# A cross-attention stage and an expert layer built into one block, with softmax division moved to ScalarE

## The diff under test

Three things are done. The cross attention and the expert layer become one block: the expert layer's tokens are turned, its logits computed and its first gates begun inside the last slots, its tiles lie in places of the work area that are free by then, and its weights are sent for inside the cross attention. For self-attention slots VectorE only inverts the sums, and ScalarE multiplies the two halves of the probabilities by them; ScalarE also scales the inputs ahead of their rounding. VectorE's order in a slot is changed: the division of the slot before comes first, and the rounding of the contexts stands between the maxima and the sums of squares. On GpSimd the powers of the units stand between the two steps of the rounding. The expert layer of the second layer keeps its loads in another order, and its generators stop in one more place.

```diff
+        def normalise(slot):                          # ScalarE
+            act.wait_ge(rs_ready, of_kind(slot))
+            for t in range(NT):
+                cols = slice(t * S, (t + 1) * S)
+                last = nc.scalar.activation(pr[:, slot % 2, cols], pr[:, slot % 2, cols], ACT.Copy,
+                                            scale=rs[:, slot % 2, t:t + 1])
+            last.then_inc(pc_ready, 1)
...
+        def input_scaled(b, kind):                    # ScalarE
...
+            for c in range(HC):
+                last = nc.scalar.activation(yin[:, i % 2, c * S:(c + 1) * S], lnT[:, c, :], ACT.Copy,
+                                            scale=g.b_ins[:, j, c:c + 1])
+            last.then_inc(yin_ready, 1)
...
         for slot in range(FIRST, NSLOT + 3):          # ScalarE
             for n in left(slot):
                 leave(n)
...
             if 0 <= slot - 2 < NSLOT:
                 probs_turned(slot - 2)
+            if slot == NSLOT + 1:
+                next(ahead)
+            if 0 <= slot - 1 < NSLOT and tasks[(slot - 1) % NTASK][0] == "c":
+                normalise(slot - 1)
             for n in begun(slot):
                 if n in norm_of:
                     squares(n)
             if 0 <= slot < NSLOT:
                 probs(slot)
...
         def normalise(slot):                          # VectorE
             j = slot % 2
             dve.wait_ge(p_ready, slot + 1)
             if tasks[slot % NTASK][0] == "c":
-                rows, sums = pr[:, j, :].rearrange("p (t k) -> p t k", t=NT), rs[:, j, 0:NT]
+                nc.vector.reciprocal(rs[:, j, 0:NT], rs[:, j, 0:NT]).then_inc(rs_ready, 1)
+                return
...
         for slot in range(FIRST, NSLOT + 3):          # VectorE
             b, n = slot // NTASK, slot % NTASK
+            if 0 <= slot - 1 < NSLOT:
+                normalise(slot - 1)
             for u in begun(slot - 1):
                 if u in norm_of:
                     unit_normed(u)
             if 0 <= slot < NSLOT:
                 maxima(slot)
-            if 0 <= slot - 1 < NSLOT:
-                normalise(slot - 1)
-            for u in begun(slot):
-                if u in norm_of:
-                    unit(u)
             pair = pair_at(slot - 3)
             if pair is not None:
                 dve.wait_ge(yq_ready, pair + 1)
                 fp8_step(nc, after, ybf[:, pair % 2, :], mbf[:, pair % 2, :]).then_inc(ym_ready, 1)
+            for u in begun(slot):
+                if u in norm_of:
+                    unit(u)
+            if slot in (NSLOT + 1, NSLOT + 2):
+                next(ahead)
...
             if 0 <= slot - 1 < NSLOT:                 # TensorE, end of a slot
                 probs_turn(slot - 1)
+            if slot == NSLOT - 2:
+                pe.wait_ge(ring_out, len(units))
+                next(ahead)
+            elif slot == NSLOT:
+                next(ahead)
+            elif slot == NSLOT + 1:
+                next(ahead)
+            elif slot == NSLOT + 2:
+                pe.wait_ge(yq_ready, B * NPAIR)
+                next(ahead)
...
-        part(lambda: xattn0(nc, g, load_in_xattn0))
-        def expert_layer():
-            c, gates_used, _ = ffn(nc, g, "c_", 0)
+        def middle_stages():
+            b, load_blocks, used, normed = xattn0(nc, g)
+            c, gates_used, _ = ffn(nc, g, "c_", 0, normed)
             with nc.Block() as block:
                 @block.sync
                 def _(sp):
-                    load_in_ffn0(sp)
+                    load_blocks(sp, load_in_xattn0)
+                    sp.wait_ge(*used["proj"])
+                    load_experts(sp, 0)
+                    sp.wait_ge(*used["ring"])
+                    load_up(sp, 0)
+                    sp.wait_ge(*used["all"])
+                    load_attn1(sp)
                     gates_used(sp)
                     load_attn1_rows(sp)
                 @block.tensor
                 def _(pe):
-                    rest(c.tensor(pe))
+                    ahead = c.tensor(pe)
+                    b.tensor(pe, ahead)
+                    rest(ahead)
```

More of the change, by code:

```diff
@@ L602, in ffn @@
 def ffn(nc, g, pre, layer, rows_ready=None):
-    ps, w = g.ps, Carve(g.work)
+    ps = g.ps
+    if layer == 0:
+        w_r, w_x, w_route, w_wt, w_tmp, w_rest, w_act, w_h0, w_h1 = (
+            Carve(g.work, at, end) for at, end in ((15072, 16096), (13024, 14048), (14048, 15072), (12288, 12800),
+                                                   (0, 512), (1024, 1536), (6144, 8192), (1536, 6144), (8192, 12288)))
+    else:
+        w = w_r = w_x = w_route = w_wt = w_tmp = w_rest = w_act = w_h0 = w_h1 = Carve(g.work)
     NE, NR, TOPK = (64, 64, 6) if layer == 0 else (8, 9, 2)
@@ L618, in ffn @@
         " ".join(pre + n for n in "g u s sg gu h y var room lg_less sel".split()))
[L619 to L636, removed]
+    r = w_r.f32(HT, H)
+    xT = w_x.f32(HC, HS)
+    sc, rep = w_route.f32(HT, NX), w_route.f32(HT, NX)
+    v8 = w_route.f32(HT, 8)
+    msk, mskb = w_route.f32(HT, NE), w_route.bf16(HT, NE)
+    carry, rsum, gate = w_route.f32(NE), w_route.f32(HT), w_route.f32(HT)
+    wt = w_wt.f32(HT, NW)
+    tmp = w_tmp.f32(HT, NR)
+    st, mv, rstd = w_tmp.f32(HT, 6), w_tmp.f32(HT, 2), w_tmp.f32(HT)
+    rest = w_rest.f32(HS)
+    if layer:
+        wa, wb = w.bf16(HS), w.bf16(HS)
+    sg = w_act.f32(2, HS)
+    gu = w_act.f32(2, HS)
+    hT = [(w_h0 if c < 9 else w_h1).f32(HS) for c in range(FC)]
     ident, tri, ones = g.ident, g.tri, g.onesb
@@ L749, in tensor @@
             gate_up(b, 1)
+            if b == 0:
+                yield
             turn_weights(b)
@@ L936, in vector @@
             less_max(0)
+        else:
+            choose(0)
         yield
-        route(0)
+        if layer:
+            choose(0)
+        within_capacity(0)
         for b in range(HB):
@@ L1083, in xattn0, with of_kind @@
     NPAIR = len(pair_end)
+    def of_kind(slot):
+        kinds = [task[0] for task in tasks]
+        kind = kinds[slot % NTASK]
+        return slot // NTASK * kinds.count(kind) + kinds[:slot % NTASK + 1].count(kind)
     def chunks_of(m):
@@ L1151, in xattn0 @@
     inputs = [e for slot in range(FIRST, NSLOT) for e in inputs_at(slot)]
[L1153 to L1212, removed]
-                if kind == "c":
[L1214 to L1247, removed]
-                last.then_inc(pt_ps, 1)
-            def values(slot):
-                b, n = slot // NTASK, slot % NTASK
-                kind, h = tasks[n]
-                pe.wait_ge(pt_ready, slot + 1)
-                if h % 8 == 0:
-                    pe.wait_ge(ring_out, out(b, "v", h // 8, 1) if kind == "c" else out(b, "vx", h // 8))
-                first = slot if kind == "x" or h % 2 == 0 else slot - 1
-                if first:
-                    pe.wait_ge(yq_ready, pair_at(first - 1) + 1)
-                if kind == "c":
-                    for k in range(NT):
-                        last = nc.tensor.matmul(ps[:, 3, (h % 2) * S:(h % 2 + 1) * S],
-                                                v[:, k, (h // 2) * P:(h // 2 + 1) * P],
-                                                pT[:, slot % 2, k * S:(k + 1) * S],
-                                                start=k == 0, stop=k == NT - 1)
@@ new lines, in sync, with send_proj @@
+    def sync(sp_, load):
+        def send_proj(half):
+            for m in range(4 * half, 4 * half + 4):
+                sp_.dma_start(g.wproj[:, m * BLOCK:(m + 1) * BLOCK].bitcast(F32),
+                              g.blocks[FIRST_BLOCK["proj"] + m]).then_inc(wproj_loaded, 16)
+        for j, (b, kind, m) in enumerate(loads):
+            if j >= RING:
+                sp_.wait_ge(pj_ps, last_use[loads[j - RING]] + 1)
+            at = j % RING * BLOCK
+            sp_.dma_start(g.ring[:, at:at + BLOCK].bitcast(F32),
+                          g.blocks[FIRST_BLOCK[kind] + m]).then_inc(block_loaded[j % RING], 16)
+            if j in (2, 3):
+                send_proj(j - 2)
+            if j == 6:
+                load(sp_)
@@ new lines, in tensor, with project, turn, scores @@
+    def tensor(pe, ahead):
+        def project(n):
+            b, kind, head, t, slot = units[n]
+            bank = ps[:, BANK[n % 3], :]
+            if n >= 3:
+                pe.wait_ge(ring_out, n - 2)
+            if kind == "z":
+                pe.wait_ge(z_ready, b + 1)
+                for c in range(HC):
+                    for i in range(NT):
+                        last = nc.tensor.transpose(bank[:, c * S + i * P:c * S + (i + 1) * P],
+                                                   z[:, i, c * P:(c + 1) * P], ident)
+            elif kind in ("kx", "vx"):
+                cols = head * P if kind == "kx" else G * P + head * 512
+                for k in range(HC):
+                    last = nc.tensor.matmul(bank, g.condT2[:, k, b * P:(b + 1) * P], wkx[:, k, cols:cols + 512],
```

(174 more changed lines are left out.)

496 lines of the change are left out of this document (222 added, 274 removed).

## The computation

```python
def xattn(hidden_states, cond, ...):                 # 16 heads, 8 groups, head size 128
    ln_out = _ln(hidden_states, ln_w, ln_b)
    q  = _ln(_fp8_linear_pertensor(ln_out, wq, wq_scale, q_in_scale), ...)
    k  = _ln(_fp8_linear_pertensor(ln_out, wk, wk_scale, k_in_scale), ...)
    v  = _fp8_linear_pertensor(ln_out, wv, wv_scale, v_in_scale)
    core = _gqa(q, k, v)                             # over the 256 tokens themselves
    qx = _ln(_fp8_linear_pertensor(ln_out, wqx, wqx_scale, qx_in_scale), ...)
    kx, vx = split(cond @ w_kv_x.T)
    xout = _gqa(qx, kx, vx)                          # over 64 condition tokens
    catq = _div_clamp_fp8(concat([core, xout]), proj_smooth)   # rounded to fp8
    return catq @ wproj.T * (proj_in_scale * proj_w_scale)

def ffn(x, ...):                                     # 64 experts, 6 for each token, capacity 128
    shared = silu(g_s) * y_s @ w_shared_down
    scores = sigmoid(x_flat @ w_gate)
    _, topk_idx = top_k(scores, 6)
    w = normalised scores of the chosen experts, 0 where the expert's capacity is used up
    return shared + sum over experts of w * ((silu(g_r) * v_r) @ w_down)

x = _layernorm(x + xattn(x, ctx_2048, ...))
x = _layernorm(x + ffn(x, ...))
```

## The kernel as it stood

| | before |
|---|---|
| median of 3 runs | 1778.14 us (1776.84 to 1781.18) |
| profiled execution, its own time | 1780.68 us |
| its span in the trace | 1778.9 us |
| granted TensorE clock, mean | 0.962 |
| PE (TensorE matmul) busy | 1566.1 us, 88% |
| DVE (VectorE) busy | 1112.9 us, 63% |
| ACT (ScalarE) busy | 720.3 us, 40% |
| POOL (GpSimd) busy | 775.3 us, 44% |

### Its profile

One profiled execution on the slowest core, in us unless ns is written; L12 is line 12 of the kernel. 1 busy time (PEld: TensorE's weight loads), 2 busy tenths in 40 slices (PEclk: granted clock), 3 DMA queues, 4 the chain that ended last, 5 costly groups with the idle time before them and its releaser, 6 DMA issues. The chain is left out here.

```text
span 1778.9 us, 23726 instructions
## 1 busy us (share of the span) xinstructions
PE 1566.1 (88%) x7370; PEld 1130.9 (64%) x7370; DVE 1112.9 (63%) x2878; ACT 720.3 (40%) x1740; POOL 775.3 (44%) x907
## 2 busy tenths in 40 slices
PE   7889578898889888699997789989989986899998
PEld 7888457777677677546554456656656655764746
DVE  4798368888888787443323576767766763753231
ACT  3566346556566565321101344434444442421010
POOL 4985245556555564300003456656655753210101
PEclk9999889999999999799998899999999998989999
DMA  8444373312321330160021000000000003100000
GB/s 304 158 190 167 145 309 115 119 72 95 119 103 70 116 126 14 63 247 1 0 84 60 1 1 1 1 1 1 1 1 1 1 1 118 39 1 0 12 0 12
DMA packets 37196, 127.68 MB, mean 72 GB/s; under 512 B 6128, under 2 KB 22768, under 8 KB 24400
## 3 DMA queue, kind: packets, MB, share of 16 engines
q1 hardware_dynamic: 37072, 126.17, 19.0%
HBM read 104.14 MB, written 22.02 MB: 71 GB/s over the span
## 5 line engine op out<-in xcount | busy, mean ns | idle before, releaser
L126 POOL TENSOR_TENSOR x_and_work<-x_and_work 128x512 f32<-128x512 f32 (+1 forms) x22 | 23.5, 1069 | 438.5 <-DVE x_and_work L118 437.9
L1724 PE MATMUL ps<-big,x_and_work 128*128 128x512 f32 x384 | 188.2, 614 | 0.0
L1521 POOL TENSOR_TENSOR x_and_work<-x_and_work,consts 128x4 f32<-128x4 f32 x88 | 89.5, 1023 | 180.5 <-DVE x_and_work L1402 179.8
L1749 PE MATMUL ps<-consts,x_and_work 128*128 128x128 f32 x532 | 91.1, 294 | 62.6 <-DVE x_and_work L2084 31.2
L798 ACT ACTIVATE x_and_work<-ps 128x512 f32<-128x512 f32 (+1 forms) x68 | 40.6, 597 | 234.8 <-PE ps L695 234.8
L1749 PEld LDWEIGHTS ps<-consts,x_and_work 128*128 128x128 f32 x532 | 62.9, 147 | 111.1 <-POOL x_and_work L1700 47.8
L910 DVE TENSOR_TENSOR x_and_work<-ps,x_and_work 128x512 f32<-128x512 f32 (+1 forms) x66 | 45.6, 691 | 140.0 <-PE ps L701 139.3
L695 PE MATMUL ps<-x_and_work,side 128*128 128x512 f32 (+1 forms) x272 | 132.1, 609 | 0.7 <-ACT x_and_work L2480 0.7
L701 PE MATMUL ps<-x_and_work,side 128*128 128x512 f32 (+1 forms) x272 | 128.7, 596 | 0.0
L1198 PE MATMUL ps<-ring,xq 128*128 128x512 f32 x384 | 119.8, 443 | 7.1 <-issue 5.9
L730 PE MATMUL ps<-big,x_and_work 128*128 128x256 f32 (+1 forms) x544 | 123.8, 384 | 0.0
(11 more groups left out here) (323 smaller groups left out, 4051.0 us busy)
## 6 DMA issues: line engine op xcount, KB each, us to landing
ring<-blocks SPq DMA_DIRECT2D x48, 1024.0 KB, 4.9
blocks<-ring SPq DMA_DIRECT2D x20, 1024.0 KB, 3.9
wproj<-blocks SPq DMA_DIRECT2D x8, 1024.0 KB, 12.6
side<-in_f_wg SPq DMA_DIRECT2D x2, 2112.0 KB, 8.6
side<-in_f_wu SPq DMA_DIRECT2D x2, 2112.0 KB, 11.0
big<-in_b_wproj SPq DMA_DIRECT2D x1, 4096.0 KB, 28.9
big<-in_f_wd SPq DMA_DIRECT2D x2, 2048.0 KB, 16.4
big<-in_b_wq SPq DMA_DIRECT2D x1, 2048.0 KB, 13.3
```

Source lines behind the costliest of these rows:

```text
L1521: nc.gpsimd.tensor_tensor(rr[:, i % 2, :], ss[:, i % 2, :], g.minus_half[0:P, 0:HG], ALU.pow).then_inc(rr_ready, 1)
L1724: last = nc.tensor.matmul(ps[:, PJ_BANK[u % 2], :], xT[:, b % 2, c, t * P:(t + 1) * P], wt[:, c, cols], start=c == 0, stop=c == HC - 1)
L1749: last = nc.tensor.transpose(ps[:, BANK[n % 2], a * P:(a + 1) * P], tile, ident)
```

## Expected

The prediction took TensorE's 110 us of work as the floor of a cross-attention batch; 1778 less 36 us (four batches of 9 idle us) and 18 us (the join) gave 1724 us, range 1702 to 1748.

## Timing with the edit

New time over old: 0.9754, so faster.

The kernel after takes 1734.94 us (median of 4 runs, 1732.2 to 1735.4) against 1777.49 us before on the same chip (median of 4 runs): a ratio of 0.9754, interval 0.9736 to 0.9773, 42.6 us less. The range held it; the forecast was 11 us too fast. The profiled execution took 1735.19 us, its span is 1733.2 us.

What follows compares the result with a forecast made beforehand.

Steps and rivals of the forecast that it cites:

- The slots: Cross attention: of TensorE's 15 idle us a batch 9 go as VectorE's division moves to ScalarE, 36 us over four batches.
- The loop that the prediction named: Self-attention slots: scores, row maxima, division, turning of weights, next scores; VectorE's 1.13 us division stands inside, behind the following slot's maximum.
- VectorE's load: Cross-attention batch: some 19 us of division and about 5 of input scaling leave VectorE, from 103.21 to about 79 us.
- ScalarE's 88 against 90: Cross-attention batch: two passes per self-attention slot and input scaling add 16 us to ScalarE's 73.82, to about 90.
- The scaling of the inputs: Cross-attention batch: input scaling takes about 5 us off VectorE and puts 3 us onto ScalarE.
- The join: Tail between cross attention and expert layer: turning of tokens, logits and first gates run in the last slots, weights load earlier; 18 us.
- What comes behind the join: After the first expert matmul with token weights: the forecast sum has no term for this part.
- The way to the other side: Self-attention slots: ScalarE's two passes delay the next exponentials, 0.6 us a slot, 38 us, less 18 for the join: 1798; slower 0.04.

## Review

### Why the prediction was right, and where it was not

In the cross attention a slot is the attention of one head over the tokens, or of two heads over the condition; 24 slots make a batch, and there are four batches. Inside a slot the maxima are taken before the exponentials, whose sums then divide the probabilities of that slot.

The main cause: the kernel is 42.6 us faster (1734.94 against 1777.49 us) through two things of about equal size. The join of cross attention and expert layer in one block, with the scaling of the inputs on ScalarE, is worth 20.0 us: a kernel with these alone, and the slots as before, took 1758.99 us against 1779.02 before, run beside it. At its last scores it was 10.0 us ahead of before, and the tail from there to the first matmul with token weights took 32.4 us in place of 49.6. The new slot is worth the other 24.1 us (1758.99 to 1734.94; two sets of runs of the kernel after differ by 2 us), and only as a whole. The sums are inverted first in VectorE's slot, which takes 0.16 us, and ScalarE does the long division, so that the long division neither waits behind the next maxima nor holds them up in VectorE's queue. The rounding of the contexts is moved ahead as well. With the same division on VectorE in the same early place the kernel took 1748.51 us; with the inversion behind the maxima 1776.49 us.

**Direction and range: right.** Forecast 1724 us in 1702 to 1748, faster with 0.93; measured 1734.94.

**The slots, forecast 9 us a batch and 36 in all: the size came near, the reason was half wrong.** A batch went from 123.6 and 126.1 us to 114.6 and 117.0, and 33.0 us were gained at the last scores of the cross attention. The forecast took the gain from the work that leaves VectorE. The step that failed is that one: with the division moved to ScalarE, but the inversion left behind the maxima and the rounding in its old order, VectorE had only 82.8 us of a 127.3 us batch to do, and the kernel took 1775.14 us, 16.2 us more than with the slots of before (1758.99). The loop that the prediction named, scores, maxima, division, turning of the weights, is what counted, but putting the division ahead of the maxima without taking it off VectorE made it slower too, 1771.32 us: ScalarE then waited 18.1 us a batch for the maxima, against 8.6, and TensorE 11.0 us for normed heads, against 2.9. Both edits together gave 1744.97. That 9 of TensorE's 15 idle us would go was an expectation without a row behind it, and that it was met is luck: 10.0 of the 33.0 us were there without any of the new slot.

**VectorE's load, forecast 79 us a batch, measured 86.1 and 87.9; ScalarE's 88 against 90.** What left VectorE was as forecast: 19.1 us of divisions and 5.2 of scaling in the batch from 391.0 us of before. What stayed got 7.9 us longer. Most of it, 4.9 us, is in the 22 instructions of 128x4 that finish the means of squares: 3.8 us before, 8.7 after.

**The order of the rounding was not priced.** The contexts (the values weighted by the probabilities) are rounded to fp8 on VectorE and GpSimd; in the new slot VectorE does this ahead of the sums of squares that norm the heads, and GpSimd its first step ahead of the powers made of these sums. The move is worth 10.0 us beside the new division (1744.97 to 1734.94): TensorE's wait for rounded contexts, 5.2 us a batch before, is 3.0 without the move and gone with it. Beside the old late division on VectorE the same move costs 24.6 us (1758.99 to 1783.58): sums and powers then come later, VectorE waits 13.7 us a batch for the powers (4.7 without the move), and this wait stands ahead of the next maxima, for which ScalarE waits 20.7 us in place of 8.6. VectorE's and GpSimd's part of the move were not run apart.

**The scaling of the inputs, some 5 us of VectorE's work in the forecast, was part of the same 36 us.** With the join, the scaling on ScalarE and the slots otherwise as before, a batch took 120.7 and 123.2 us, 2.9 us less than before in both. The scaling is the only change of work inside these slots, but no run changed it alone, so that it is the cause is not shown.

**The join, forecast 18 us: about right.** From the last self-slot scores to the first weighted expert matmul it is 30.1 us in place of 49.6, 19.5 less; with the two blocks apart again and the new slots kept, this stretch took 17.8 us more and the kernel 14.0 us more (1748.96 us).

**What comes behind the join, forecast unchanged: wrong, and in the profiled execution this is most of the missing 11 us.** At the first expert matmul with weights this execution is 52.5 us ahead, close to the 54 (36 and 18) of the forecast; at the end only 45.7. In the first to last spread of the last expert layer all ten profiles of changed kernels show 150.4 or 150.5 us where before shows 148.7; its cause is open. The rest lies in the second cross attention, whose code is unchanged: 96.8 us at a granted clock of 0.85 against 91.6 at 0.92 before. The kernel after, run again, took 90.8 us there at 0.92, and lost only 2.7 us behind that first expert matmul (51.9 us ahead there, 49.2 at the end). So a term of some 5 us belongs to single executions. Over the ten profiles the part behind that matmul took 2.0 to 9.4 us more than in before's one trace; whether before varies as much could not be seen.

**The way to the other side was real, but not by its mechanism.** The prediction's rival was that the two passes in ScalarE's in-order queue would delay the next exponentials by 0.6 us a slot, 38 us in all, for 1798 us. With the new slot but the inversion behind the maxima the kernel took 1776.49 us, 17.5 more than with the slots of before (1758.99). There the passes held up the queue by their wait for the inverted sums, 22.8 us a batch, more than by their length: the change itself has the same passes, but VectorE's work for the slot before comes first, ScalarE waits 2.3 us a batch for the sums, and the kernel is faster.

The Trainium skill, "Perfetto Trace Analysis", section "Optimizing Scalar/DVE Operations", says that if VectorE is saturated, offloading some work to ScalarE may make sense. The runs agree only with the inversion first: with the old slots VectorE was busy 83% of a batch (102.07 of 123.20 us); the offload alone cost 16.2 us, and with the inversion first it saved 14.0 (1758.99 to 1744.97).

VectorE's division is shorter where it does not run beside GpSimd's rounding. In before:

```profile
714.45 1.16 POOL L1545 TENSOR_TENSOR cq<-x_and_work 128x512 fp32r<-128x512 f32 x1
...
715.02 1.13 DVE L1440 TENSOR_TENSOR x_and_work<-x_and_work 128x512 f32<-128x512 f32 x1
...
723.27 0.69 DVE L1440 TENSOR_TENSOR x_and_work<-x_and_work 128x512 f32<-128x512 f32 x1
```

GpSimd is idle at the second one. Of the sixteen 128x512 divisions in the batch from 391.0 us, the four with no 128x512 instruction of GpSimd beside them took 0.69 us and the others 1.03 to 1.52. So of the 19.1 us of divisions some 8 were waiting for GpSimd, an estimate (19.1 less 16 x 0.69). With VectorE dividing first in the slot and the rounding moved ahead, twelve of a batch's sixteen took 0.69 us. The change has the same cost elsewhere: of the 22 instructions of 128x4 named above, the thirteen beside one of GpSimd's 128x512 rounding steps took 0.24 to 0.59 us, the nine others 0.16. The Trainium skill, "SBUF — State Buffer", section "Who interferes with whom", says that a VectorE instruction with two inputs in SBUF contends with a GpSimd instruction that reads SBUF; the trace agrees.

### What to carry to other kernels

In a pipeline where each engine takes its queue in order, find for each long instruction what stands behind it in its own queue and who waits for that, before counting its load: moving the same division saved 14 us or cost 12 to 16, by where its parts stood. If a long step must come early, leave only its short part (here 0.16 us) in the crowded queue and give the long part to another engine. Parts of such a change are not to be judged one by one: early division, division on ScalarE and early rounding, each added alone to the old slots, made this kernel slower (by 12.3, 16.2 and 24.6 us), and together they saved 24.1.

### What the runs showed of the hardware

The same instructions of the second cross attention ran at either of two lengths, about 91 and 97 us, in executions of kernels with the same code there, one kernel run twice among them. In the longer one the granted clock is lower over parts of it: eight 128x256 matmuls at 1473.20 us of after took 3.55 us, in before 1.97 us at 1525.97, about half the speed, as at the lower of the clock's two levels (1.2 and 2.4 GHz). TensorE had been busy with transposes and short matmuls ahead of it in both. What brings it about was not found; it is of the size of the difference between single runs of one kernel (1731.94 to 1738.4 us). The stretch ahead of it, the second attention, varies too: 545.8 to 550.8 us in the ten profiles of changed kernels, 546.1 in before.
